# A fused vision-transformer tower: fp16 graph channels split on GpSimd, fp16 gate logits, three steps moved

## The chip, the cores and the metric

One core of a Trainium2 chip. The metric is the device time of one execution in microseconds (us). Engines: PE (TensorE matmul; PEld is its weight load), DVE (VectorE), ACT (ScalarE), POOL (GpSimd), SP (SyncE, which only issues DMAs here). A queue name with q (SPq, POOLq) is an engine's sequencer or DMA queue.

## The reference, cut to what matters

64 images go through a tokenizer (shifted patches, an image-wide norm, a convolution) to 170 tokens of 128 channels each, the first one a constant token. Then:

```
h = h + graph(layernorm(h))
h = h + ffn(layernorm(h))

graph(x):  g   = A x                          # normalized adjacency over the 128 channels
           h_c = relu(g * W1[c] + b1[c])      # c = 0..3, four "graph channels"
           out = plain-weight @ x + sum_c M_c @ h_c + constant   # M_c: A, W2 and Wp folded into one 128x128 matrix
ffn(x):    causal attention, 2 heads of 64 with l2-normalized q and k, projection to y
           gate = softmax(y @ gate_W + gate_b)                   # 8 experts
           out  = sum_e gate[e] * (gelu(y @ W1[e] + b1[e]) @ W2[e] + b2[e])   # hidden 512
```

## The kernel before, in words

**Layout.** Activations lie with the 128 channels on the partitions and tokens along the free axis. The 64 images make 16 groups of 4, so a group has T = 680 columns, worked as two halves of TH = 340 (one PSUM bank each, a "pair" of banks per buffer) or, where tokens lie on the partitions, as 8 tiles of 85. A large SBUF tile, `area`, is cut by hand into buffers: `dev`, `sq`, `h1` (4 x 680 fp32), `xh`, `qs`, `kb`, `sqq`, `part_h`, `part_l`, `hid`, `hh`, `hl`, `gbc` (the gate, broadcast), `tmp`, `y32`, `yh`, `yl` and others. The profile names all of them `area`; all PSUM is `pair`.

**Precision.** Most products are made of fp16 halves: a value x is kept as hi = fp16(x) and lo = fp16(x - hi), and a product takes three fp16 passes (hi hi, hi lo, lo hi), as in `of_xn` (L762), `of_hx`, `experts_in` (L965) and `experts_out` (L983). The four graph channels (L816, `both` at L757), the gate's logits (L957 to 963) and the attention products are fp32, which PE runs as two instructions for each matmul in the source.

**Order.** Each engine runs its own program, written out by hand; semaphores tie them. After a prologue (tokenizer, sums over images, weight preparation, the first steps of groups 0 and 1) the program goes through the groups: attention(g), then ffn(g), with PE, ACT and DVE looping. ffn(g) is 35 slots: slot s does experts_in(s) for s < 32 (8 experts, 4 chunks of hidden each) and experts_out(s - 3), `LAG` = 3. In a slot ACT makes gelu in fp32 (L620) and, for three chunks of four, again in fp16 as the high part (L625); DVE casts the fourth (L1393) and subtracts for the low part (L1395). After every fourth experts_out DVE weighs the expert (L1408: two instructions of 340 columns, PSUM times `gbc` into `tmp`), which is called weigh(e) here, and POOL adds `tmp` to the output in DRAM by DMA (L459). The slots in which weigh(e) stands on DVE are 6, 10, ... 34, ahead of that slot's subtraction.

The work of the following groups is threaded into these slots by tables: `LN2_SLOTS` (second LayerNorm of g+1: var2 and roots2 in slot 1, hx in slot 3, cast and hx_lo in slot 4), `GATE_SLOTS`, `QK_SLOTS` (queries and keys of g+1) and `EARLY_SLOTS` (first LayerNorm and graph input of g+2: fix0 in slot 5 and fix1 in slot 6 on DVE, tok_hi in 11, ... edges in 28 on PE, relu0 to relu3 in 28 to 31 on ACT, L548). In each slot an engine first does the expert's part and then these steps; on PE they stand between experts_in(s) and experts_out(s - 3). In slots 32 and 33 PE makes the scores of g+1, DVE their maxima (L1295) and the bias from them (`nbias`, L1298), ACT the exponentials (L584). POOL has nothing between its DMAs but one subtraction per group (`tokens_lo`, L419), and in group 0 the hi and lo split of the experts' weights (L425, L427).

attention(g) on PE: `plain` and channel 0 of the graph of g+1, values (which wait for weigh(7) of the group before, as it reads the same PSUM), channel 1, turns of the probabilities of images 0 and 1, channel 2, weighted sums, turns and sums in alternation (L904, L916), channel 3, projections to y (L923), and the mean of the second LayerNorm. DVE normalises the probabilities of the four images (L1303, L1310) and copies what PE turned (L1329, L1317), then adds the graph's result to the tokens (`h2`, L1263), takes the deviation (`dev2`, L1268) and splits y (`y_parts`, L1323 and L1325). At the end PE makes the gate's logits from the fp32 y (L961): 8 tiles, y as the stationary operand and the 8 columns of gate_W moving. DVE adds the bias (L1354) and goes on to the softmax over experts (L1357 to L1373) with a tanh on ACT (L613) in between. experts_in(0) follows on PE, after `yl_ready`.

Of the kernel before, what the change touches and what calls it, by code (L numbers as in the profile page):

```python
# [22 lines left out]
F16 = mybir.dt.float16  # L23
# [11 lines left out]
D = 128  # L35
# [27 lines left out]
EARLY_SLOTS = {"fix0": 5, "fix1": 6, "fix2": 8, "fix3": 9, "tok_hi": 11, "mean": 18, "dev": 17, "sq": 19,  # L63
# [39 lines left out]
def vit_tower(nc, first1, first0, cells1, cells0, pack_a, pack_b, edge, w1, w2, out):  # L103
    with ExitStack() as ctx:
# [35 lines left out]
        gate_ws, gate_bs, b2_s = packs["gate_w"], packs["gate_b"][0:QC, :], packs["b2"]  # L140

# [15 lines left out]
        gcn_m = sb("gcn_m", [128, 4 * D])  # L157
        gcn_c = sb("gcn_c", [128, 1])
# [52 lines left out]
        dev, sq, h1 = take(T), take(T), take(4 * T)  # L211
        sqk, fix = h1[:, 0:T], h1[:, T:T + NB * NP * NP]
        xh, qs, kb, sqq = (take(T) for _ in range(4))
        xh_h, xh_l = take(T // 2).bitcast(F16), take(T // 2).bitcast(F16)
# [49 lines left out]
        g_ps, h1_ready, gcn_ps, h2_ready = map(sem, ("g_ps", "h1_ready", "gcn_ps", "h2_ready"))  # L264
        mean2_ps, dev2_ready, sq2_ready, var2_ps = map(sem, ("mean2_ps", "dev2_ready", "sq2_ready", "var2_ps"))
# [124 lines left out]
        def _(pool):  # L390
# [29 lines left out]

            def split(e):
                pool.wait_ge(w_in[e], 32)
                for k, (hi, lo) in enumerate(((w1h, w1l), (w2h, w2l))):
                    w, src = slice(e * FF, (e + 1) * FF), staged[e][k]
                    pool.tensor_copy(hi[:, w], src).then_inc(whi_done, 1)  # L425
                    pool.wait_ge(whi_done, 2 * e + k + 1)
                    pool.tensor_tensor(lo[:, w], src, hi[:, w], ALU.subtract).then_inc(wlo_done, 1)  # L427
# [42 lines left out]
        def _(act):  # L470
# [65 lines left out]
            def early(g, step):  # L536
# [63 lines left out]
            def attention(g, later, ahead):  # L600
# [11 lines left out]
                act.wait_ge(lg_step, 3 * (g + 1))  # L612
# [26 lines left out]
            def chain(n):  # L639
                for step in steps_in(FIRST_0, n):  # L640
                    early(0, step)
                for step in steps_in(GRAPH_0, n):
                    graph(0, step)
                for step in steps_in(QK_0, n):
                    queries_keys(0, step)
                for step in steps_in(FIRST_1, n):
                    early(1, step)
# [35 lines left out]
        def _(pe):  # L683
# [127 lines left out]
            def graph(g, step):  # L811
# [4 lines left out]
                if step in range(4):  # L816
                    last = both(gcn_m[:, step * D:(step + 1) * D], two(h1[:, step * T:(step + 1) * T]),
                                start=False, stop=(step == 3))
                    if step == 3:
                        last.then_inc(gcn_ps, 1)  # L820
# [183 lines left out]
            def ffn(g, ahead):  # L1004
                for slot in range(SLOTS + LAG):
                    if slot < SLOTS:
                        experts_in(g, slot)
                        for step in steps_in(LN2_SLOTS, slot):
                            graph(g + 1, step)
# [9 lines left out]
                    if slot >= LAG:  # L1019
                        experts_out(g, slot - LAG)  # L1020

            def chain(n):
                for step in steps_in(FIRST_0, n):
                    early(0, step, later=False)
                for step in steps_in(GRAPH_0, n):
                    graph(0, step)
# [35 lines left out]
        def _(dve):  # L1062
            v = nc.vector
            def prepare(p):
# [36 lines left out]
                if p in (7, 8, 9):  # L1101
# [3 lines left out]
                    v.tensor_tensor(lo[:, :], src, hi[:, :], ALU.subtract).then_inc(split_step, 1)  # L1105
                if p == 7:
# [224 lines left out]
            def attention(g, later, ahead):  # L1331
# [16 lines left out]
                if ahead:  # L1348
# [9 lines left out]
                dve.wait_ge(lg_step, 3 * g + 2)  # L1358
# [169 lines left out]
```

## Time and profile before

| what | value |
| --- | --- |
| median of 3 runs | 1547.23 us (1546.29 to 1547.5) |
| profiled execution, its own time | 1546.54 us |
| its span on the core | 1544.4 us |
| PE busy | 1480.5 us, 96% |
| DVE busy | 1214.5 us, 79% |
| ACT busy | 1083.9 us, 70% |
| POOL busy | 192.8 us, 12% |
| granted TensorE clock, mean | 0.984 |

Busy time is the union of an engine's instructions. Matmuls overlap in the pipeline, so a group's mean duration is longer than the distance from one to the next; that distance is what the chain of waits shows. A bracket at the end of a row in a timeline gives the engine's idle time before the instruction and what released it. Line numbers are those of this kernel.

### The profile page before, as it was taken

The numbers are of one execution on the slowest core, as the hardware profiler recorded it, in microseconds if no ns is written. First come the engines' busy times: TensorE is split into PE (matmuls) and PEld (weight loads), VectorE is DVE, ScalarE is ACT, GpSimd is POOL, SyncE is SP. The second block draws the span as 40 slices with busy tenths as digits, with TensorE's granted clock in tenths as the row PEclk, the third lists the DMA queues.
The fourth block names the chain that finished last, engine by engine and source line by source line (L and its number), as shares of the span: only waits on it lengthen the run. The fifth ranks groups of instructions, "written<-read, shape, count | busy, mean of one in ns | idle before, by whom it ended". The sixth has DMA issues, their size and how long they took to land.

```text
span 1544.4 us, 31017 instructions
## 1 busy us (share of the span) xinstructions
PE 1480.5 (96%) x10879; PEld 1016.1 (66%) x10879; DVE 1214.5 (79%) x2567; ACT 1083.9 (70%) x1861; POOL 192.8 (12%) x223
## 2 busy tenths in 40 slices
PE   6898899999999999999999999999999999999998
PEld 4554666666666666666666666666666667667665
DVE  6768798878788787878788787888788787877765
ACT  5232577777777777786777777786777777777756
POOL 1134042010101010110101010110101010100101
PEclk9999899999999999999999999999999999999989
DMA  7866053333323242433233242433333242434334
GB/s 242 200 149 145 1 164 46 100 45 100 45 77 68 28 116 37 104 44 102 40 95 50 37 107 36 109 45 100 45 97 46 56 85 34 110 44 104 52 92 55
DMA packets 40339, 125.54 MB, mean 81 GB/s; under 512 B 5744, under 2 KB 5744, under 8 KB 38128
## 3 DMA queue, kind: packets, MB, share of 16 engines
q0 software_dynamic: 22464, 55.81, 26.0%
q1 hardware_dynamic: 17696, 69.28, 12.5%
q8 instruction: 19, 0.31, 0.1%
q14 instruction: 16, 0.13, 0.0%
q10 hardware_dynamic: 144, 0.01, 0.0%
HBM read 68.98 MB, written 50.48 MB: 77 GB/s over the span
## 4 chain that ended last, share of the span: by engine, by line
PE 67%; DVE 22%; issue 6%; ACT 4%; DVEq 1%; DMA 1%; POOLq 0%; ACTq 0%
PE pair L998 21%; PE pair L979 17%; PE pair L759 10%; DVE area L1395 6%; PE pair L746 4%; PE pair L916 3%; PE pair L904 2%; DVE root_t L1230 2%; PE pair L889 2%; DVE area L1408 2%; DVE area L1393 2%; PE pair L923 2%; PE pair L840 1%; PE pair L787 1%; PE pair L871 1%
## 5 line engine op out<-in xcount | busy, mean ns | idle before, releaser
L620 ACT ACTIVATE area<-pair,pack_b_sb 128x680 f32<-128x680 f32 x512 | 422.4, 828 | 219.6 <-PE pair L979 215.0
L1395 DVE TENSOR_TENSOR area<-area 128x680 f16<-128x680 f32 x512 | 445.5, 873 | 142.9 <-ACT area L625 138.2
L998 PE MATMUL pair<-area,ws 128*128 128x340 f16 x3072 | 527.2, 307 | 13.0 <-DVE area L1408 12.0
L979 PE MATMUL pair<-area,ws 128*128 128x340 f16 x3072 | 526.3, 308 | 0.4 <-ACT area L625 0.4
L998 PEld LDWEIGHTS pair<-area,ws 128*128 128x128 f16 x3072 | 286.8, 98 | 171.3 <-DVE area L1408 44.7
L979 PEld LDWEIGHTS pair<-area,ws 128*128 128x128 f16 x3072 | 297.3, 98 | 143.6 <-ACT area L625 0.5
L625 ACT ACTIVATE area<-pair,pack_b_sb 128x680 f16<-128x680 f32 x384 | 316.0, 823 | 0.0
L459 POOL DMA_DIRECT2D tower_out<-area x128 | 109.5, 855 | 1215.0 <-DVE area L1408 1162.9
L1408 DVE SCALAR_TENSOR_TENSOR area<-pair,pack_b_sb,area 128x340 f32<-128x340 f32 x256 | 134.0, 565 | 15.6 <-PE pair L998 15.3
L584 ACT ACTIVATE area<-pair,nbias,root 85x85 f32<-85x85 f32 (+1 forms) x256 | 112.3, 466 | 3.0 <-DVE nbias L1298 3.0
L746 PE MATMUL pair<-area,pack_a_sb 128*128 128x392 f32 (+1 forms) x260 | 96.0, 514 | 17.5 <-DVE area L1217 14.4
L746 PEld LDWEIGHTS pair<-area,pack_a_sb 128*128 128x128 f32 x260 | 50.9, 206 | 54.6 <-DVE area L1217 26.6
L759 PE MATMUL pair<-area,gcn_m 128*128 128x340 f32 x256 | 86.6, 462 | 0.0
L1393 DVE CAST area<-area 128x680 f16<-128x680 f32 x128 | 66.8, 522 | 20.6 <-ACT area L620 14.5
L548 ACT ACTIVATE area<-pair,pack_b_sb 128x680 f32<-128x680 f32 x64 | 59.1, 933 | 15.9 <-PE pair L759 15.3
L1217 DVE TENSOR_TENSOR area<-area,pack_a_sb 128x728 f32<-128x728 f32 x65 | 61.7, 996 | 0.3 <-PE pair L746 0.3
L598 ACT ACTIVATE area<-pair 128x340 f32<-128x340 f32 x32 | 14.5, 453 | 64.0 <-PE pair L923 64.0
L1310 DVE TENSOR_SCALAR area<-area,rs 85x85 f32<-85x85 f32 (+1 forms) x256 | 55.7, 278 | 2.3
L584 ACT ACTIVATION_READ_ACCUMULATOR area<-pair,nbias,root 85x1 f32 x256 | 55.2, 215 | 0.0
L528 ACT ACTIVATE ht<-pair 128x392 f32<-128x392 f32 (+1 forms) x26 | 19.8, 871 | 50.2 <-PE pair L746 50.2
L1317 DVE COPY area<-pair 85x510 f32<-85x510 f32 x64 | 42.4, 681 | 16.0 <-PE pair L904 16.0
L759 PEld LDWEIGHTS pair<-area,gcn_m 128*128 128x128 f32 x256 | 44.9, 192 | 13.9 <-issue 0.5
(209 smaller groups left out, 1634.4 us busy)
## 6 DMA issues: line engine op xcount, KB each, us to landing
tower_out<-area POOLq DMA_DIRECT2D x128, 340.0 KB, 4.6
area<-gate_scratch SPq DMA_DIRECT2D x16, 1360.0 KB, 10.0
area<-gate_scratch SPq DMA_DIRECT2D x16, 1020.0 KB, 7.2
area<-cells SPq DMA_DIRECT2D x16, 392.0 KB, 5.3
area<-cells POOLq DMA_DIRECT2D x14, 392.0 KB, 6.6
area<-area POOLq DMA_DIRECT2D x14, 392.0 KB, 4.8
tower_out<-ht SPq DMA_DIRECT2D x16, 340.0 KB, 2.3
area<-gate_scratch SPq DMA_DIRECT2D x16, 340.0 KB, 4.6
```

The costliest lines, as they stand in the source:

```text
L459: pool.dma_start(out[:, g * T:(g + 1) * T], tmp[e % 2], accum_op=ALU.add).then_inc(out_done, 16)
L584: nc.scalar.activation(probs[:, b * SCORE + o0:b * SCORE + o0 + w], score_ps_at(b)[:, h, c * QC:c * QC + w], ACT.Exp, bias=nbias[:, n:n + ...
L620: nc.scalar.activation(two(hid[slot % NHID]), halves(hid_ps[slot % 2]), ACT.Gelu_apprx_tanh, bias=col(COL_B1 + slot)).then_inc(hid_ready, 1)
L625: nc.scalar.activation(two(hh[slot % NPART]), halves(hid_ps[slot % 2]), ACT.Gelu_apprx_tanh, bias=col(COL_B1 + slot)).then_inc(hhi_act, 1)
L746: last = mm(cells_ps(p, j), conv_w[:, shift * D:(shift + 1) * D], xg[n % XG][:, c0 * BZ:c1 * BZ], start=(shift == 0), stop=(shift == SHIFT ...
L759: last = mm(fr_ps[:, j, 0:TH], lhs, rhs[:, j, :], start=start, stop=stop)
L979: last = mm(hid_ps[slot % 2][:, j, 0:TH], lhs[:, w], rhs[:, j * TH:(j + 1) * TH], start=(i == 0), stop=(i == 2))
L998: last = mm(eo_ps[:, j, 0:TH], lhs[:, w], rhs[:, j * TH:(j + 1) * TH], start=(m % CH == 0 and i == 0), stop=(m % CH == CH - 1 and i == 2))
L1217: v.tensor_tensor(xg[n % XG].rearrange("p (j b) -> p j b", b=BZ), src[:, c0 * BZ:(c0 + NP) * BZ].rearrange("p (j b) -> p j b", b=BZ), gv, ...
L1393: v.tensor_copy(hh[slot % NPART], hid[slot % NHID]).then_inc(hhi_dve, 1)
L1395: v.tensor_tensor(hl[slot % NPART], hid[slot % NHID], hh[slot % NPART], ALU.subtract).then_inc(hlo_ready, 1)
L1408: v.scalar_tensor_tensor(tmp[e % 2][:, j * TH:(j + 1) * TH], eo_ps[:, j, 0:TH], b2_s[:, e:e + 1], gbc[:, e * T + j * TH:e * T + (j + 1) * ...
```

## The change

Four edits.

1. **Graph channels** (groups 2 to 15). ACT writes the four ReLU outputs as fp32 into four buffers that are free at that time (`xh`, `sqq`, `dev`, `sq`). POOL makes hi and lo of each (`relu_parts`: a copy and a subtraction of 128x680) into the space of `h1`, channels 0 and 1 after expert 5's output DMA and channels 2 and 3 after expert 6's. PE does each channel as three fp16 passes over two halves, with the matrix `gcn_m` split once into hi and lo by POOL in the prologue. Groups 0 and 1 keep the fp32 form.
2. **Gate logits.** gate_W is split once into hi and lo side by side (16 columns, on DVE in the prologue). For each tile PE multiplies y's high part with the 16 columns and y's low part with the 8 high ones. The tiles go by halves of 4, each in front of the matching half of experts_in(0), after that half's `yl_ready`. DVE first adds the two columns of each expert from PSUM (a reduction), then the bias, in place.
3. **Second LayerNorm's cast** on PE, in slot 4: behind experts_out(1) instead of ahead of it.
4. **fix0 and fix1** on DVE: slots 6 and 7 instead of 5 and 6.

The diff, cut to its core:

```diff
-EARLY_SLOTS = {"fix0": 5, "fix1": 6, ...
+EARLY_SLOTS = {"fix0": 6, "fix1": 7, ...
...
+        gate_hl = sb("gate_hl", [128, 2 * E], F16)
+        gcn_h, gcn_l = (sb(n, [128, 4 * D], F16) for n in ("gcn_h", "gcn_l"))
+        h1_h, h1_l = (h1[:, 2 * n * T:2 * (n + 1) * T].bitcast(F16) for n in range(2))
+        relu = (xh, sqq, dev, sq)
...
 # gpsimd
+            def relu_parts(g, c):
+                half = slice(c * T, (c + 1) * T)
+                pool.wait_ge(h1_ready, 4 * g + c + 1)
+                pool.tensor_copy(h1_h[:, half], relu[c]).then_inc(relu_hi, 1)
+                pool.wait_ge(relu_hi, 4 * (g - 2) + c + 1)
+                pool.tensor_tensor(h1_l[:, half], relu[c], h1_h[:, half], ALU.subtract).then_inc(relu_lo, 1)
...
+            pool.wait_ge(dve_prep, PREP_DVE)
+            pool.tensor_copy(gcn_h[:, :], gcn_m[:, :]).then_inc(gcn_split, 1)
+            pool.wait_ge(gcn_split, 1)
+            pool.tensor_tensor(gcn_l[:, :], gcn_m[:, :], gcn_h[:, :], ALU.subtract).then_inc(gcn_split, 1)
...
             def weigh(g, later=True, ahead=True):
...
+                    if e in (E - 3, E - 2) and ahead:
+                        for c in range(2):
+                            relu_parts(g + 2, 2 * (e - E + 3) + c)
 # scalar
-                    nc.scalar.activation(two(h1[:, c * T:(c + 1) * T]), halves(fr_ps), ACT.Relu,
+                    dst = relu[c] if later else h1[:, c * T:(c + 1) * T]
+                    nc.scalar.activation(two(dst), halves(fr_ps), ACT.Relu,
 # tensor
-                if step in range(4):
+                if step in range(4) and later:
+                    w, src = slice(step * D, (step + 1) * D), slice(step * T, (step + 1) * T)
+                    pe.wait_ge(gcn_split, 2)
+                    pe.wait_ge(relu_lo, 4 * (g - 2) + step + 1)
+                    both(gcn_h[:, w], two(h1_h[:, src]), start=False, stop=False)
+                    both(gcn_h[:, w], two(h1_l[:, src]), start=False, stop=False)
+                    last = both(gcn_l[:, w], two(h1_h[:, src]), start=False, stop=(step == 3))
+                if step in range(4) and not later:
                     last = both(gcn_m[:, step * D:(step + 1) * D], two(h1[:, step * T:(step + 1) * T]),
                                 start=False, stop=(step == 3))
...
-                pe.wait_ge(pt_ready, NB * (g + 1))
-                for t in range(TILES):
-                    if t % NB == 0:
-                        pe.wait_ge(y_ready, 2 * g + t // NB + 1)
-                    last = mm(eo_ps[0:QC, 0, t * E:(t + 1) * E], y32[:, t * QC:(t + 1) * QC], gate_ws,
-                              start=True, stop=True)
+            def logits(g, j):
+                if j == 0:
+                    pe.wait_ge(pt_ready, NB * (g + 1))
+                pe.wait_ge(yl_ready, 2 * g + j + 1)
+                for t in range(j * NB, (j + 1) * NB):
+                    c, y = 2 * t * E, slice(t * QC, (t + 1) * QC)
+                    mm(eo_ps[0:QC, 0, c:c + 2 * E], yh[:, y], gate_hl[:, :], start=True, stop=False)
+                    last = mm(eo_ps[0:QC, 0, c:c + E], yl[:, y], gate_hl[:, 0:E], start=False, stop=True)
                 last.then_inc(logit_ps, 1)
...
             def experts_in(g, slot):
...
                     if slot == 0:
-                        pe.wait_ge(yl_ready, 2 * g + j + 1)
+                        logits(g, j)
...
             def ffn(g, ahead):
...
                         for step in steps_in(LN2_SLOTS, slot):
-                            graph(g + 1, step)
+                            if step != "cast":
+                                graph(g + 1, step)
...
                     if slot >= LAG:
                         experts_out(g, slot - LAG)
+                    if slot == LN2_SLOTS["cast"]:
+                        graph(g + 1, "cast")
 # vector
+                if p == 9:
+                    v.tensor_copy(gate_hl[:, 0:E], gate_ws).then_inc(split_step, 1)
+                    dve.wait_ge(split_step, 9)
+                    v.tensor_tensor(gate_hl[:, E:2 * E], gate_ws, gate_hl[:, 0:E], ALU.subtract).then_inc(split_step, 1)
...
-                dve.wait_ge(logit_ps, g + 1)
+                dve.wait_ge(logit_ps, 2 * (g + 1))
                 lg3 = lg[:, :].rearrange("p (t e) -> p t e", e=E)
-                v.tensor_tensor(lg3, eo_ps[0:QC, 0, 0:TILES * E].rearrange("p (t e) -> p t e", e=E),
-                                gate_bs.unsqueeze(1).broadcast_to([QC, TILES, E]), ALU.add).then_inc(lg_step, 1)
-                dve.wait_ge(lg_step, 3 * g + 1)
+                v.tensor_reduce(lg3, eo_ps[0:QC, 0, 0:2 * TILES * E].rearrange("p (t n e) -> p t e n", n=2, e=E),
+                                AX.X, ALU.add).then_inc(lg_step, 1)
+                dve.wait_ge(lg_step, 4 * g + 1)
+                v.tensor_tensor(lg3, lg3, gate_bs.unsqueeze(1).broadcast_to([QC, TILES, E]), ALU.add).then_inc(lg_step, 1)
```

The counts that later waits on `lg_step` look for go from 3 to 4 per group.

## Rows read from the trace of the kernel before

Times are us from the span's start unless marked ns.

**Rows 1.** Page, part 4: shares of the chain that ended last.

```profile
PE 67%; DVE 22%; issue 6%; ACT 4%; DVEq 1%; DMA 1%; POOLq 0%; ACTq 0%
```

**Rows 2.** Chain in order of time, one steady group: start, us, what.

```profile
936.68 0.87 PE pair L759 x6
...
951.17 1.34 PE pair L871 x24
...
954.62 1.18 PE pair L759 x4
```

**Rows 3.** Timeline of DVE, 959 to 979: start, us, line, tiles [idle before, releaser].

```profile
964.15 0.51 DVE L1325 TENSOR_TENSOR area<-area 128x340 f16<-128x340 f32 x1
964.61 0.22 DVE L1354 TENSOR_TENSOR lg<-pair,pack_b_sb 85x64 f32<-85x64 f32 x1
...
977.63 0.39 DVE L1241 SCALAR_TENSOR_TENSOR area<-conv_u,img,conv_b 128x169 f32<-128x169 f32 x1
...
978.54 1.04 DVE L1408 SCALAR_TENSOR_TENSOR area<-pair,pack_b_sb,area 128x340 f32<-128x340 f32 x2
```

**Rows 4.** Timeline of PE, 962 to 980.

```profile
963.09 1.48 PE L961 MATMUL pair<-pack_b_sb,area 128*85 128x8 f32 x16
...
971.93 0.80 PE L787 MATMUL pair<-ident,root 85*128 85x85 f32 x8 [0.59 <-DVE root L1234]
...
979.16 1.09 PE L998 MATMUL pair<-area,ws 128*128 128x340 f16 x6 [0.35 <-DVE area L1408]
```

**Rows 5.** Two POOL lines: count, ns min/median/max, first and last start.

```profile
L419 POOL TENSOR_TENSOR area<-ht,area x14: 1466/1470/1476, 216.0 to 1335.0; 128x680 f16<-128x680 f32 x14
...
L425 POOL CAST ws<-stage_sb x16: 602/889/1485, 99.7 to 233.7; 128x512 f16<-128x512 f32 x16
```

**Rows 6.** Timeline of DVE, 937 to 958.5: slots 29 to 34 and softmax.

```profile
940.90 0.87 DVE L1395 TENSOR_TENSOR area<-area 128x680 f16<-128x680 f32 x1 [1.91 <-ACT area L625]
...
943.15 0.87 DVE L1395 TENSOR_TENSOR area<-area 128x680 f16<-128x680 f32 x1 [0.42 <-ACT area L625]
...
945.39 0.87 DVE L1395 TENSOR_TENSOR area<-area 128x680 f16<-128x680 f32 x1 [1.38 <-ACT area L625]
...
947.58 1.28 DVE L1295 TENSOR_REDUCE mx<-pair 85x4 f32<-85x340 f32 x2
948.90 0.16 DVE L1298 SCALAR_TENSOR_TENSOR nbias<-mx,root 85x8 f32<-85x8 f32 x1
949.01 1.05 DVE L1408 SCALAR_TENSOR_TENSOR area<-pair,pack_b_sb,area 128x340 f32<-128x340 f32 x2
...
951.32 0.17 DVE L1303 RECIPROCAL rs<-sm 85x4 f32<-85x4 f32 x1 [0.28 <-ACT area L584]
...
957.05 0.69 DVE L1317 COPY area<-pair 85x510 f32<-85x510 f32 x1 [0.28 <-PE pair L904]
...
958.25 0.68 DVE L1317 COPY area<-pair 85x510 f32<-85x510 f32 x1 [0.52 <-PE pair L904]
```

**Rows 7.** Timeline of all engines, 990 to 993.2.

```profile
990.84 1.47 POOL L419 TENSOR_TENSOR area<-ht,area 128x680 f16<-128x680 f32 x1 [1.45 <-ACT area L539]
...
990.95 1.41 DVE L1230 SCALAR_TENSOR_TENSOR root_t<-root 85x32 f32<-85x32 f32 x1
...
992.84 0.19 DVE L1230 SCALAR_TENSOR_TENSOR root_t<-root 85x32 f32<-85x32 f32 x1
```

**Rows 8.** Timeline of DVE in group 0, 207 to 227.5.

```profile
209.26 1.04 DVE L1408 SCALAR_TENSOR_TENSOR area<-pair,pack_b_sb,area 128x340 f32<-128x340 f32 x2
...
221.51 2.60 DVE L1395 TENSOR_TENSOR area<-area 128x680 f16<-128x680 f32 x2
```

**Rows 9.** Timeline of all engines, 937 to 944.

```profile
937.59 0.92 ACT L548 ACTIVATE area<-pair,pack_b_sb 128x680 f32<-128x680 f32 x1
...
943.03 0.84 POOL L459 DMA_DIRECT2D tower_out<-area  x1 [6.72 <-DVE area L1408]
```

**Rows 10.** Stretch of the last attention stage: us, busy by engine, PEclk, DMA share.

```profile
1450.00:1480.00 30.00, 26.11 (x194) 18.57 (x192) 18.55 (x48) 16.68 (x46) 1.78 (x2) 0.76 0.22 32
```

More of the change, by code:

```diff
@@ L62 @@
             "cast": 16, "kn": 15}
-EARLY_SLOTS = {"fix0": 5, "fix1": 6, "fix2": 8, "fix3": 9, "tok_hi": 11, "mean": 18, "dev": 17, "sq": 19,
+EARLY_SLOTS = {"fix0": 6, "fix1": 7, "fix2": 8, "fix3": 9, "tok_hi": 11, "mean": 18, "dev": 17, "sq": 19,
                "var": 21, "root0": 21, "root1": 21, "root2": 22, "cast": 25, "xn": 24, "xn_lo": 25, "edges": 28,
@@ L264, in vit_tower @@
         g_ps, h1_ready, gcn_ps, h2_ready = map(sem, ("g_ps", "h1_ready", "gcn_ps", "h2_ready"))
+        relu_hi, relu_lo, gcn_split = map(sem, ("relu_hi", "relu_lo", "gcn_split"))
         mean2_ps, dev2_ready, sq2_ready, var2_ps = map(sem, ("mean2_ps", "dev2_ready", "sq2_ready", "var2_ps"))
@@ L534, in var_evac, with early @@
                                      bias=eps[0:QC, at:at + 1], scale=scale).then_inc(var_out[kind], 1)
-            def early(g, step):
+            def early(g, step, later=True):
                 if step == "tok_hi":
@@ L611, in attention @@
                     graph(g + 1, "sq2")
-                act.wait_ge(lg_step, 3 * (g + 1))
+                act.wait_ge(lg_step, 4 * (g + 1))
                 nc.scalar.activation(lge[:, :], lg[:, :], ACT.Tanh, scale=0.5).then_inc(lge_ready, 1)
@@ L640, in chain @@
                 for step in steps_in(FIRST_0, n):
-                    early(0, step)
+                    early(0, step, later=False)
                 for step in steps_in(GRAPH_0, n):
@@ L646, in chain @@
                 for step in steps_in(FIRST_1, n):
-                    early(1, step)
+                    early(1, step, later=False)
             sums_first()
@@ L809, in early, with graph @@
                     of_xn(adj_h[:, :], adj_l[:, :]).then_inc(g_ps, 1)
-            def graph(g, step):
+            def graph(g, step, later=True):
                 if step == "plain":
@@ L815, in graph @@
                     of_xn(plain_h[:, :], plain_l[:, :], stop=False)
-                if step in range(4):
+                if step in range(4) and later:
[6 more added lines that the diff above has]
+                if step in range(4) and not later:
                     last = both(gcn_m[:, step * D:(step + 1) * D], two(h1[:, step * T:(step + 1) * T]),
                                 start=False, stop=(step == 3))
-                    if step == 3:
-                        last.then_inc(gcn_ps, 1)
+                if step == 3:
+                    last.then_inc(gcn_ps, 1)
                 if step == "mean2":
@@ L933, in graph_of @@
                         for step in steps:
-                            graph(g + 1, step)
+                            graph(g + 1, step, later)
                 if not later:
@@ L1008, in ffn @@
                         for step in steps_in(LN2_SLOTS, slot):
-                            graph(g + 1, step)
+                            if step != "cast":
+                                graph(g + 1, step)
                         for step in steps_in(GATE_SLOTS, slot):
@@ L1025, in chain @@
                 for step in steps_in(GRAPH_0, n):
-                    graph(0, step)
+                    graph(0, step, later=False)
                 for step in steps_in(QK_0, n):
@@ L1350, in attention @@
                 y_parts(g, 1)
-                dve.wait_ge(logit_ps, g + 1)
+                dve.wait_ge(logit_ps, 2 * (g + 1))
                 lg3 = lg[:, :].rearrange("p (t e) -> p t e", e=E)
-                v.tensor_tensor(lg3, eo_ps[0:QC, 0, 0:TILES * E].rearrange("p (t e) -> p t e", e=E),
-                                gate_bs.unsqueeze(1).broadcast_to([QC, TILES, E]), ALU.add).then_inc(lg_step, 1)
-                dve.wait_ge(lg_step, 3 * g + 1)
+                v.tensor_reduce(lg3, eo_ps[0:QC, 0, 0:2 * TILES * E].rearrange("p (t n e) -> p t e n", n=2, e=E),
+                                AX.X, ALU.add).then_inc(lg_step, 1)
+                dve.wait_ge(lg_step, 4 * g + 1)
+                v.tensor_tensor(lg3, lg3, gate_bs.unsqueeze(1).broadcast_to([QC, TILES, E]), ALU.add).then_inc(lg_step, 1)
+                dve.wait_ge(lg_step, 4 * g + 2)
                 v.tensor_reduce(gm[:, 0:TILES], lg3, AX.X, ALU.max).then_inc(lg_step, 1)
-                dve.wait_ge(lg_step, 3 * g + 2)
+                dve.wait_ge(lg_step, 4 * g + 3)
                 v.tensor_tensor(lg3, lg3, gm[:, 0:TILES].unsqueeze(2).broadcast_to([QC, TILES, E]),
```

## The prediction, made before any run of the changed kernel

> **What bounds the kernel now.** I read the chain of waits first, then the timeline of each engine through one steady group (the one whose attention stage begins at 949 us). The shares of the chain say that PE sets two thirds of the time and DVE over a fifth [rows 1], so a saving of PE is worth only what the stage it lies in lets through. The chain in order of time gives PE's prices: a run of six fp16 matmuls of 340 columns takes 0.87 us, the four fp32 halves of one graph channel 1.18, and 24 fp16 matmuls of 128 columns 1.34 [rows 2]. The group then falls into three parts. From weigh(7) (949.0) to the split of y (964.15) PE and DVE run neck and neck. From there to weigh(0) at 978.54 DVE alone is the chain: split of y, the gate's chain, slots 0 to 5, the LayerNorm and fix0 stand back to back [rows 3], and PE, which has less to do there, ends by waiting for that weigh(0) (0.35 us idle before 979.16) [rows 4]. After it PE is mostly full. The pattern returns every 86.1 us: 13 intervals between 216.0 and 1335.0 [rows 5].
>
> **Graph channels on PE.** Four channels of 1.18 become four of 0.87 [rows 2]: 0.31 x 4 = 1.24 us of PE less per group, in the 14 attention stages that take the split form (group 2 on). Not all of it can arrive. DVE works from weigh(7) at 949.01 to the fourth normalise, which ends at 957.05 - 0.28 = 956.77, with one idle of 0.28 in between, before 951.32 [rows 6]. The fourth image's turn of probabilities can't start before that, so its copy (958.25 now, after 0.52 of idle) comes at most about 0.5 earlier; channel 3 behind it saves its own 0.31. With DVE unmoved, that is -0.82 per group.
>
> **ReLU split on GpSimd.** ScalarE's four ReLUs keep their length and only write elsewhere. New are four copies and four subtractions on POOL. The subtraction has its twin: a 128x680 TENSOR_TENSOR of the same types takes 1.47 [rows 5]. The copy at 512 columns takes 0.60 at its shortest [rows 5], so about 0.8 at 680: 2.25 per channel, 9 us per group. POOL has the time, but it does not work beside DVE. While that POOL operation ran, a DVE operation of two SBUF operands, 0.19 us long otherwise, took 1.41 and ended with it [rows 7]; the pair stands all 14 times. In group 0, two of DVE's subtractions beside POOL's weight copies took 2.60, where each is 0.87 elsewhere [rows 6, 8]. A weigh, which has one operand in PSUM, kept its length (1.04 for two beside POOL, 1.05 without) [rows 6, 8]. So each POOL operation takes its turn with DVE's SBUF work, and I carry that through the stretch:
>
> ReLU 0 ends at 938.5 [rows 9]; POOL then copies and subtracts until 941.2, and slot 29's low part (940.90) runs 0.3 late, to 942.0. Channel 1 takes 942.0 to 944.25; slot 30's low part (943.15) ends at 945.0, 1.0 late. POOL issues its DMA (0.84) [rows 9] and copies channel 2 until 945.95; slot 31's (945.39) ends at 946.75. Subtraction 2 runs until 948.15, beside the first maxima, which read PSUM and go on; the small nbias behind them has two SBUF operands and waits for it. Channel 3 fills 948.2 to 950.55, while the second maxima (1.28) end at 949.45; the second nbias waits again, and weigh(7) starts at 950.55, not at 949.01: 1.5 us late [rows 6]. Behind weigh(7) on DVE stand the four normalises and the copies, and PE's values wait for it too. The low parts themselves cost nothing: experts_out reads them three slots later, and DVE had up to 1.9 us of idle before them [rows 6]. On POOL's own queue the wait for a ReLU holds back expert 6's output DMA, from 943.0 to 944.3 [rows 9], and expert 7's behind it; their buffers are written again by the next group's weighs, some 30 us later, so nobody waits.
>
> Of the 1.5, 0.28 goes into the idle before 951.32; the fourth normalise ends near 958.0. PE, early by then, starts the fourth turn at about 958.1, some 0.6 later than now, and channel 3 gives 0.31 back: +0.3 per group. Bounds: -0.82 if POOL's work were hidden, +0.65 if slot 31's low part gets ahead of channel 2 (0.4 later again). The Trainium skill (SBUF - State Buffer, "Who interferes with whom") counts a tensor_scalar in a two-port mode among the operations that contend, which would hold normalise as well; no row here shows one beside POOL, and in my order POOL is done by then. I take +0.3, as the contention is measured for each kind of operation that stands in the way: 14 x 0.3 = 4.2.
>
> **Gate logits.** The 16 fp32 matmuls (1.48) run beside DVE's split of y today, and the bias add starts as the split ends (964.61 against 964.15 + 0.51) [rows 3, 4]. The new ones read that split: for the second half PE starts after 964.66, runs 8 small fp16 matmuls and then releases DVE. At the nearest fp16 row, 1.34 / 24 = 0.056 each [rows 2], that is 0.45, and some 0.2 for the last to come through and the signals (a run of six has 1.09 in the timeline, 0.87 in the chain) [rows 2, 4]: 0.7. DVE has the added reduction too, 128 numbers from PSUM; the add over 64 takes 0.22 [rows 3], so about 0.3. Sum +1.0 on the part where DVE is the chain; bounds 0.75 (matmuls at half the price, reduction at 0.22) and 1.3 (at the fp32 price). ScalarE's tanh and first gelu move by as much, off the path: DVE stays behind them. On PE slot 0's second half and slot 1 queue behind the new wait, and ScalarE's gelus need them, but those come after the tanh anyway. SP's broadcast of the gate follows DVE's copy and leaves 1.0 later, with slots 2 to 5 still between it and weigh(0).
>
> The Trainium skill (TensorE: Matmul & The Clock Gate, "Back-to-back issue gap") gives about 81 ns per weight load and matmul at 128 columns in a sustained stream. The trace has 56 at that width, and the measurement decides; by the page's figure the logits would cost 0.2 us more per group, an estimate of 3 us over the run.
>
> **fix0 and the cast.** fix0 stands between slot 5's low part and weigh(0): 978.54 - 977.63 = 0.91 [rows 3]. In slot 6 it goes behind weigh(0), so weigh(0) is 0.9 earlier on DVE; fix1 follows it, into idle time. The roots come 1.0 later, so the cast alone would make PE late. Behind experts_out(1) (0.87) the cast's wait, 0.59 now [rows 4], is filled; without that move PE and not DVE would come last at 979. I give it 0 by itself. Logits and fix0 together: +0.1 in the 14 groups that have a fix, 1.4; in the last two nothing is taken back, 2 x 1.0 = 2.0.
>
> **Start.** Two small DVE operations and POOL's split of the 128x512 matrix, about 0.6 + 1.47 x 512 / 680 = 1.7 [rows 5], beside a convolution in which PE is mostly the bound: between 0 and 2.2, taken as 0.5.
>
> **Sum.** 4.2 + 1.4 + 2.0 + 0.5 = +8.1. The profiled execution took 1546.54 (span 1544.4), 0.7 below the median of the runs and inside their spread: 1554.6, say 1555. No change is what lies within 0.2%, 3.1 us, about what a measurement of this kernel can tell.
>
> **Rivals.**
> *POOL is covered.* If DVE's idle time before the low parts (1.9, 0.4 and 1.4 us) took up the waits, so that weigh(7) stayed at 949.0, the seam gives its -0.82: 14 x (-0.82 + 0.1) + 2.5 = -7.6, 1539, faster. For: that idle is there [rows 6]. Against: two POOL operations fall behind the maxima, where DVE has no idle. It turns to this side where weigh(7) is less than about 1.0 late.
> *Half and half.* If nbias slips in between channel 3's copy and its subtraction, weigh(7) is 0.8 late, the seam gives about -0.25: 14 x (-0.15) + 2.5 = +0.4, 1547, no change. The order of arrival at the two engines decides, within 0.4 us.
> *The gate's chain has slack.* If the logits cost DVE only half of what I price while fix0 still gives 0.9, each group gains 0.5 there: 8.1 - 16 x 0.5 = 0.1, 1547, no change. Against: the chain shows DVE without a break worth the name there, and PE waiting at its end [rows 4].
> *The clock falls.* In 1450 to 1480 us, with the last attention stage in it, which has no graph work, the granted clock averaged 0.76 [rows 10]: 30 x 0.24 x 2 = 14 us at 1.2 GHz instead of 2.4, and PE had waited in it (26.1 of the 30 us busy). The changed stage has less for PE and new waits; if the clock fell in a third of the groups, each for some 7 us of PE's work at half speed, that is 5 x 3.5 = 17 more, 1572; in all of them far more.
>
> **How the numbers follow.** Forecast 0.49 (its own range 1550.5 to 1566, from the bounds of seam and logits); POOL covered 0.26; half and half 0.13; slack in the gate's chain 0.04; clock 0.08. Faster is the covered case, 0.26; same 0.13 + 0.04 = 0.17; slower 0.49 + 0.08 = 0.57. The range 1540 to 1567 leaves out the clock's case and the lower half of the covered one, about 2 in 10.
>
> **What would show it.** Right: DVE's nbias of over 1 us beside POOL's subtractions, weigh(7) 1.2 us further from weigh(6), 0.6 to 0.8 of idle before the gate's first operation, and from that to weigh(0) 0.6 less than now, a group's period of 86.4. Wrong: nbias at 0.17 and a period below 86.0 (covered); a granted clock below 1 between 262 and 1400 us; PE idle before 979 with weigh(0) long done (the cast, not DVE).

## The result, and the profile after

The changed kernel takes 1542.25 us (median of 17 runs, 1537.48 to 1545.02), the kernel before 1546.84 beside it (17 runs); the ratio is 0.9972, with a 95% interval of 0.9961 to 0.9982. It is faster by 0.28%, where slower by 0.5% was forecast; the time lies within the prediction's wide range (1540 to 1567), between its rivals "covered" (1539) and "half and half" (1547), but on the other side of no change. The profiled execution took 1542.88, with a span of 1540.7.

Page of the kernel after: part 1, part 4 (shares of the chain), and one row of part 5.

```profile
PE 1462.2 (95%) x10991; PEld 994.6 (65%) x10991; DVE 1238.6 (80%) x2585; ACT 1082.8 (70%) x1861; POOL 329.9 (21%) x337
...
PE 59%; DVE 22%; issue 9%; ACT 7%; DMA 2%; DVEq 1%; ACTq 0%; POOLq 0%
...
L431 POOL TENSOR_TENSOR area<-area 128x680 f16<-128x680 f32 x56 | 89.7, 1601 | 4.6
```

PE's share of the chain fell from 67% to 59% [rows 1]: its busy time fell by 18.3 us and the span by 3.7, so it idles 78.5 us where it idled 63.9. The 56 subtractions on POOL take 1.60 us in the mean, where the undisturbed twin took 1.47 [rows 5]: they meet DVE.

**The seam.** The same stage as in [rows 6], on DVE of the kernel after. It runs some 1.9 us earlier here (slot 29's low part at 938.98, not 940.90).

```profile
938.98 0.98 DVE L1434 TENSOR_TENSOR area<-area 128x680 f16<-128x680 f32 x1 [1.90 <-ACT area L645]
939.88 1.04 DVE L1447 SCALAR_TENSOR_TENSOR area<-pair,pack_b_sb,area 128x340 f32<-128x340 f32 x2
941.23 1.62 DVE L1434 TENSOR_TENSOR area<-area 128x680 f16<-128x680 f32 x1 [0.31 <-ACT area L645]
943.47 0.95 DVE L1434 TENSOR_TENSOR area<-area 128x680 f16<-128x680 f32 x1 [0.62 <-ACT area L645]
944.35 1.27 DVE L1332 TENSOR_REDUCE mx<-pair 85x4 f32<-85x340 f32 x2
945.65 0.16 DVE L1335 SCALAR_TENSOR_TENSOR nbias<-mx,root 85x8 f32<-85x8 f32 x1
945.75 1.28 DVE L1332 TENSOR_REDUCE mx<-pair 85x4 f32<-85x340 f32 x2
947.06 0.96 DVE L1335 SCALAR_TENSOR_TENSOR nbias<-mx,root 85x8 f32<-85x8 f32 x1
947.95 1.04 DVE L1447 SCALAR_TENSOR_TENSOR area<-pair,pack_b_sb,area 128x340 f32<-128x340 f32 x2
```

POOL of the kernel after, the same stretch: copies are L429, subtractions L431, channel by channel.

```profile
939.82 0.75 POOL L429 CAST area<-area 128x680 f16<-128x680 f32 x1 [0.58 <-ACT area L568]
940.65 1.48 POOL L431 TENSOR_TENSOR area<-area 128x680 f16<-128x680 f32 x1
942.07 0.85 POOL L475 DMA_DIRECT2D tower_out<-area  x1
942.67 1.02 POOL L429 CAST area<-area 128x680 f16<-128x680 f32 x1
943.77 1.98 POOL L431 TENSOR_TENSOR area<-area 128x680 f16<-128x680 f32 x1
945.71 0.74 POOL L429 CAST area<-area 128x680 f16<-128x680 f32 x1
946.53 1.47 POOL L431 TENSOR_TENSOR area<-area 128x680 f16<-128x680 f32 x1
```

Read the two side by side. Slot 30's low part (941.23) lasts 1.62 in place of 0.87 and does its own 0.87 once channel 1's subtraction, recorded until 942.13, lets go. Channel 2's subtraction (943.77) lasts 1.98 in place of 1.47: now POOL waits for slot 31's low part. The maxima keep their 1.27 beside it. The first nbias (945.65) has its normal 0.16, since channel 2's subtraction is just over; the second (947.06) stands 0.80 behind channel 3's, and weigh(7) behind it.

**The gate's part.** DVE of the kernel after, answering to [rows 3]: end of the y split, the gate's first operations, weigh(0), fix0's first half behind it.

```profile
961.90 0.51 DVE L1362 TENSOR_TENSOR area<-area 128x340 f16<-128x340 f32 x1
963.00 0.29 DVE L1391 TENSOR_REDUCE lg<-pair 85x64 f32<-85x128 f32 x1 [0.58 <-PE pair L992]
963.32 0.22 DVE L1394 TENSOR_TENSOR lg<-lg,pack_b_sb 85x64 f32<-85x64 f32 x1
...
976.34 1.05 DVE L1447 SCALAR_TENSOR_TENSOR area<-pair,pack_b_sb,area 128x340 f32<-128x340 f32 x2
...
978.08 0.39 DVE L1278 SCALAR_TENSOR_TENSOR area<-conv_u,img,conv_b 128x169 f32<-128x169 f32 x1
```

PE of the kernel after, answering to [rows 4]: the first and last logit matmul of the second half, the products behind them, the cast (L807) and the product after weigh(0).

```profile
962.47 0.21 PE L991 MATMUL pair<-gate_hl,area 128*85 128x16 f16 x1 [0.72 <-DVE area L1362]
...
962.78 0.18 PE L992 MATMUL pair<-gate_hl,area 128*85 128x8 f16 x1
962.82 1.46 PE L1009 MATMUL pair<-area,ws 128*128 128x340 f16 x9
...
970.66 0.78 PE L807 MATMUL pair<-ident,root 85*128 85x85 f32 x8
...
976.97 1.09 PE L1028 MATMUL pair<-area,ws 128*128 128x340 f16 x6 [0.22 <-DVE area L1447]
```

DVE now idles 0.58 before the gate's first operation, and the added reduction sets the bias add back by 0.32. The cast has no idle before it any more, and PE still ends by waiting for weigh(0).

**A group, cut at five DVE events.** Each number is a difference of DVE starts or ends as in the rows above, a mean over groups 3 to 13 of the profiled execution: a = end of the y split to the gate's first operation, b = from there to weigh(0), c = weigh(0) to weigh(6), d = weigh(6) to weigh(7), e = weigh(7) to the end of the next y split. The seam is c + d + e. The last columns are the median of all runs and the ratio of the runs to those of the kernel before on the same chip, with its interval (the kernel before had 1546.2 to 1546.9 each time). That ratio differs from the quotient of the two medians by up to 0.14%.

```
kernel                   a      b      c     d     e    group    us       ratio (95%)
before                -0.05  13.93  49.18  7.32  15.65  86.03  1546.84
after                  0.58  13.35  49.31  8.07  14.47  85.77  1542.25  0.9972 (0.9961-0.9982)
graph_alone           -0.05  13.93  49.30  8.07  14.47  85.72  1541.34  0.9964 (0.9950-0.9979)
logits_alone           0.58  14.25  49.18  7.44  15.53  86.98  1561.80  1.0110 (1.0087-1.0133)
logits_back           -0.05  13.03  49.30  8.07  14.47  84.82  1529.33  0.9899 (0.9879-0.9920)
no_split               0.58  13.35  49.18  7.43  14.73  85.28  1536.87  0.9949 (0.9929-0.9969)
fix_back               0.58  14.25  49.31  8.07  14.47  86.68  1555.11  1.0050 (1.0035-1.0065)
cast_back              0.58  13.35  49.64  8.07  14.47  86.11  1548.00  1.0006 (0.9992-1.0020)
c2_early               0.58  13.34  49.31  7.32  14.73  85.29  1536.33  0.9922 (0.9898-0.9945)
late_0_6               0.58  13.35  49.31  8.61  14.47  86.32  1550.16  1.0017 (1.0003-1.0031)
c2_early_logits_back  -0.05  13.03  49.30  7.31  14.74  84.33  1521.95  0.9840 (0.9817-0.9862)
```

From before to after, c + d + e falls by 0.30 (+0.13 + 0.75 - 1.18) and a + b rises by 0.05 (+0.63 - 0.58). The 13 intervals from group 1 to group 14 sum to 1118.24 before and 1114.85 after: -3.39 of the -3.7 in span. The prediction counted 14 stages; the fourteenth lies in group 0's interval.

### The profile page after: what moved, and what is told of

Read it like the earlier page. It is cut to its first block, busy times and chain, and to the rows that moved or that the text cites. A ratio compares the mean times of both kernels' runs of the same rounds, so it can differ in the third digit from the quotient of the medians.

```text
span 1540.7 us, 31400 instructions
## 1 busy us (share of the span) xinstructions
PE 1462.2 (95%) x10991; PEld 994.6 (65%) x10991; DVE 1238.6 (80%) x2585; ACT 1082.8 (70%) x1861; POOL 329.9 (21%) x337
## 4 chain that ended last, share of the span: by engine, by line
PE 59%; DVE 22%; issue 9%; ACT 7%; DMA 2%; DVEq 1%; ACTq 0%; POOLq 0%
PE pair L1009 18%; PE pair L1028 18%; PE pair L779 6%; DVE area L1434 4%; PE pair L766 4%; DVE area L1447 3%; ACT area L645 3%; PE pair L943 3%; PE pair L931 3%; DVE mx L1332 2%; ACT area L640 2%; DVE root_t L1267 2%; PE pair L807 2%; DVE area L1347 2%; PE pair L950 2%
## 5 line engine op out<-in xcount | busy, mean ns | idle before, releaser
L1434 DVE TENSOR_TENSOR area<-area 128x680 f16<-128x680 f32 x512 | 458.2, 898 | 128.7 <-ACT area L645 124.1
L766 PE MATMUL pair<-area,pack_a_sb 128*128 128x392 f32 (+1 forms) x260 | 92.7, 499 | 17.5 <-DVE area L1254 14.4
L431 POOL TENSOR_TENSOR area<-area 128x680 f16<-128x680 f32 x56 | 89.7, 1601 | 4.6
L1432 DVE CAST area<-area 128x680 f16<-128x680 f32 x128 | 66.8, 522 | 20.3 <-ACT area L640 13.5
L429 POOL CAST area<-area 128x680 f16<-128x680 f32 x56 | 49.8, 888 | 39.5 <-ACT area L568 39.5
L931 PE MATMUL pair<-ident,area 85*85 85x85 f32 x384 | 43.1, 257 | 14.3 <-DVE area L1366 14.3
```

Source lines behind the costliest of these rows:

```text
L431: pool.tensor_tensor(h1_l[:, half], relu[c], h1_h[:, half], ALU.subtract).then_inc(relu_lo, 1)
L766: last = mm(cells_ps(p, j), conv_w[:, shift * D:(shift + 1) * D], xg[n % XG][:, c0 * BZ:c1 * BZ], start=(shift == 0), stop=(shift == SHIFT ...
L931: last = tr(eo_ps[0:QC, b % 2, n * QC:(n + 1) * QC], probs[:, b * SCORE + n * QC:b * SCORE + (n + 1) * QC], ident[0:QC, 0:QC])
L1434: v.tensor_tensor(hl[slot % NPART], hid[slot % NHID], hh[slot % NPART], ALU.subtract).then_inc(hlo_ready, 1)
```

## The experiments

Theory T1, as it stood before these runs, was read from this trace: POOL's queue ended about 0.6 us earlier than the prediction laid it, so only one nbias was caught, weigh(7) came 0.87 late and not 1.5, and TensorE's saving outweighs that. The logits still cost what was forecast, and fix0's move pays for them. T1's account of which operation escaped is put right below, under late_0_6 and in the steps. "Beside after" is the difference of medians.

### The parts alone

The graph channels alone; against the kernel after, the rest is taken back:

```diff
-"fix0": 6, "fix1": 7,
+"fix0": 5, "fix1": 6,
...
-            def logits(g, j):
...
+                for t in range(TILES):
+                    last = mm(eo_ps[0:QC, 0, t * E:(t + 1) * E], y32[:, t * QC:(t + 1) * QC], gate_ws,
+                              start=True, stop=True)
...
-                            if step != "cast":
-                                graph(g + 1, step)
+                            graph(g + 1, step)
```

> The kernel before with the graph channels' part alone: three fp16 passes, ReLU outputs split on GpSimd; the gate's logits, fix0 and the cast as before. T1 (the trace of after: weigh(7) late by 0.75 to 0.87 us, TensorE's 1.18 us back behind it, seam -0.30 us in each of some 14 groups): 1542 to 1544 us beside 1546.8, -3 to -5. Rival R1 (the prediction's own layout, weigh(7) late by 1.5 us, seam +0.3): 1550 to 1552, +3 to +5. Rival R2 (the graph part costs nothing at the seam and the whole gain of TensorE arrives, -0.8 a group): 1535 to 1537.

Measured: 1541.34, -5.0 beside its own runs of the kernel before (1546.37), 0.7 under the range that was expected. The seam is -0.31, weigh(7) as in the kernel after. T1 stands; R1 and R2 don't.

The logits alone; against the kernel before:

```diff
+                    mm(eo_ps[0:QC, 0, c:c + 2 * E], yh[:, y], gate_hl[:, :], start=True, stop=False)
+                    last = mm(eo_ps[0:QC, 0, c:c + E], yl[:, y], gate_hl[:, 0:E], start=False, stop=True)
...
+                v.tensor_reduce(lg3, eo_ps[0:QC, 0, 0:2 * TILES * E].rearrange("p (t n e) -> p t e n", n=2, e=E),
+                                AX.X, ALU.add).then_inc(lg_step, 1)
```

> The kernel before with the gate's logits in fp16 by halves alone: fix0, cast and the graph channels as before. T1 (wait for the y split 0.63 us and one more reduction 0.31 us stand on the path in each of 16 groups, and nothing gives them back since fix0 stays): 1560 to 1563 us beside 1546.8, +13 to +16. Rival R3 (the gate's chain has slack, or TensorE's shorter logits give it back): 1547 to 1551, under +5.

Measured: 1561.80, +15.4. a grows by 0.63 and b by 0.32, with the seam's sum unchanged at 72.15: +0.95 per group. The gate's chain has no slack in these groups.

The kernel after with the old logits:

```diff
-                        logits(g, j)
+                        pe.wait_ge(yl_ready, 2 * g + j + 1)
```

(and the fp32 loop as above, without the added reduction).

> The kernel after with the fp32 logits of before, all else as after. T1 (the 0.94 us of wait and reduction leave the path in each group, fix0's new place keeps its 0.9 us gain): 1527 to 1530 us, -12 to -15 beside after. Rival R3 (the gate's chain has slack): 1540 to 1543, within 3 us of after. Rival R4 (the fix0 move gains only because the gate's first operation now waits for the y split, so that its gain goes with the wait): 1541 to 1544.

Measured: 1529.33, -12.9 beside after. b falls from 13.93 in the kernel before to 13.03: fix0's move is worth 0.90 by itself, which is its 0.91 of [rows 3]. R3 and R4 fall.

### What pays for the logits

fix0 and fix1 in their old slots:

```diff
-"fix0": 6, "fix1": 7,
+"fix0": 5, "fix1": 6,
```

> The kernel after with fix0 and fix1 back in slots 5 and 6, all else as after. T1 (fix0 ahead of weigh(0) stands on the path; its move is what pays for the logits): from the gate's first operation to weigh(0) 14.2 to 14.3 us, not 13.35, and 1553 to 1557 us, +11 to +14 beside after. Rival R6 (TensorE comes last at weigh(0) anyway, fix0 lies in idle time): within 3 us of after.

Measured: 1555.11, +12.9 beside after, b at 14.25. T1 stands.

The cast ahead of slot 1's products again:

```diff
-                            if step != "cast":
-                                graph(g + 1, step)
+                            graph(g + 1, step)
...
-                    if slot == LN2_SLOTS["cast"]:
-                        graph(g + 1, "cast")
```

> The kernel after with the cast of the second LayerNorm's roots ahead of slot 4's and slot 1's products again. T1 (the prediction's step: the roots come 0.6 to 1.0 us later than before, TensorE stands for them and then comes last at weigh(0)): from the gate's first operation to weigh(0) 13.6 to 14.2 us, not 13.35, and +4 to +12 us beside after. Rival R7 (the wait is made up by TensorE before weigh(0), the cast's place is worth nothing): within 2 us of after.

Measured: 1548.00, +5.8 beside after: inside T1's range, but not where T1 looked: b stays at 13.35, and the loss is in c, +0.33. PE of this kernel shows the wait, and the product after weigh(0) in the last line:

```profile
973.48 1.03 PE L1009 MATMUL pair<-area,ws 128*128 128x340 f16 x6
975.20 0.80 PE L807 MATMUL pair<-ident,root 85*128 85x85 f32 x8 [0.69 <-DVE root L1268]
975.83 1.03 PE L1028 MATMUL pair<-area,ws 128*128 128x340 f16 x6
...
981.91 1.03 PE L1028 MATMUL pair<-area,ws 128*128 128x340 f16 x6
```

PE stands 0.69 for the roots. weigh(0), which starts at 980.89 in this trace, is not late by it, but PE is: the product behind weigh(0) comes 1.02 after its start and without idle, where in the kernel after it comes 0.63 after it and PE had waited 0.22. The distance from weigh(0) to weigh(1) grows from 8.65 to 8.98.

### What holds weigh(7)

POOL's work cut to 2 of the 680 columns, TensorE's kept (so the graph channels' products are left out of the result):

```diff
-                half = slice(c * T, (c + 1) * T)
+                half = slice(c * T, c * T + 2)
...
-                    both(gcn_h[:, w], two(h1_h[:, src]), start=False, stop=False)
+                    both(gcn_h[:, w], two(h1_d[:, :]), start=False, stop=False)
```

> The kernel after in which GpSimd copies and subtracts only 2 of the 680 columns of each ReLU channel, and TensorE's three passes read a constant fp16 tile instead of the halves (so the graph channels' products from the third group on are left out of the result; the number and shape of TensorE's instructions stay). T1 (what the seam still loses is VectorE held up beside GpSimd's four subtractions): weigh(7) follows weigh(6) by 7.2 to 7.4 us, not 8.07; seam -0.8 to -1.0 a group, 1534 to 1537 us, -6 to -9 beside after. Rival R5 (weigh(7) is late from the ReLU outputs or from TensorE's order, not from GpSimd): within 2 us of after.

Measured: 1536.87, in the range of times, though with -5.4 beside after it is short of the -6 to -9; seam -0.81, d at 7.43 (0.03 over what was expected). Against the kernel after, weigh(7) comes 0.77 earlier in c + d, but e grows by 0.26: TensorE sets the end here. The chain of this kernel has PE at 74% and DVE at 15%, and in the seam of the group followed here it stays on PE from 934.91 to 956.36, with no piece elsewhere over 0.04. The shares, and four pieces of that stretch (start, us, what):

```profile
PE 74%; DVE 15%; issue 6%; ACT 4%; DMA 1%; DVEq 0%; ACTq 0%; POOLq 0%
...
946.13 0.87 PE pair L781 x6
947.00 0.04 issue
947.04 1.19 PE pair L933 x12
948.23 0.87 PE pair L781 x6
```

POOL's queue set back to about where the prediction laid it (channel 2's copy starts 1.19 after the transfer, not 0.60):

```diff
+                if c == 2:
+                    pool.tensor_copy(pause[:, :], relu[c][:, 0:512])
                 pool.tensor_copy(h1_h[:, half], relu[c]).then_inc(relu_hi, 1)
```

> The kernel after with one more copy on GpSimd (512 columns of channel 2's output into a tile that nobody reads, some 0.56 us by the 0.75 us of a copy of 680) ahead of channel 2's copy, so that GpSimd's queue stands where the prediction laid it, about 0.6 us later than it ran. T1 (the prediction's step from GpSimd's queue to VectorE was right, only the queue's end was mis-sized): the first nbias takes 0.5 to 0.8 us in place of 0.16, weigh(7) follows weigh(6) by 8.5 to 8.8 us in place of 8.07, seam +0.1 to +0.4 in place of -0.3, 1548 to 1552 us, over the kernel before. Rival R9 (the first nbias slips in between again, or TensorE's share sets the end): weigh(7) at 8.0 to 8.2 and 1541 to 1544.

Measured: 1550.16, +0.17% (0.03 to 0.31) over the kernel before; d at 8.61 and the seam +0.24. So the sizes are T1's, and 0.6 us of POOL's time turns the sign. The way there is not T1's: the first nbias is not the one held. DVE of this kernel:

```profile
949.27 1.50 DVE L1437 TENSOR_TENSOR area<-area 128x680 f16<-128x680 f32 x1 [0.62 <-ACT area L648]
950.69 1.27 DVE L1335 TENSOR_REDUCE mx<-pair 85x4 f32<-85x340 f32 x2
951.99 0.16 DVE L1338 SCALAR_TENSOR_TENSOR nbias<-mx,root 85x8 f32<-85x8 f32 x1
952.10 1.28 DVE L1335 TENSOR_REDUCE mx<-pair 85x4 f32<-85x340 f32 x2
953.41 0.96 DVE L1338 SCALAR_TENSOR_TENSOR nbias<-mx,root 85x8 f32<-85x8 f32 x1
954.30 1.04 DVE L1450 SCALAR_TENSOR_TENSOR area<-pair,pack_b_sb,area 128x340 f32<-128x340 f32 x2
```

POOL of this kernel (the added copy is L431):

```profile
947.88 0.85 POOL L478 DMA_DIRECT2D tower_out<-area  x1
948.47 0.88 POOL L431 CAST pause<-area 128x512 f16<-128x512 f32 x1
949.07 0.97 POOL L432 CAST area<-area 128x680 f16<-128x680 f32 x1
950.12 1.97 POOL L434 TENSOR_TENSOR area<-area 128x680 f16<-128x680 f32 x1
```

Slot 31's low part is held by channel 2's copy (recorded until 950.04), 1.50 in place of 0.95, and everything behind it on DVE moves by that. Channel 2's subtraction waits for that low part in turn, so the two engines stay in step and the first nbias meets the same gap as before. This is the wait that the prediction had laid here: slot 31's low part ending at 946.75, where it ended at 946.26 in the kernel before.

Channel 2 put ahead of the sixth output's transfer:

```diff
-                        for c in range(2):
-                            relu_parts(g + 2, 2 * (e - E + 3) + c)
+                        for c in (range(3) if e == E - 3 else (3,)):
+                            relu_parts(g + 2, c)
```

> The kernel after with GpSimd's copy and subtraction of channel 2 ahead of the sixth output's accumulating transfer, channel 3 alone behind it; nothing else. T1 (weigh(7) is late because the last subtraction, 946.5 to 948.0, stands in the way of the second nbias at 947.06): the last subtraction ends 0.6 to 1.0 us earlier, the second nbias takes 0.15 to 0.4 us in place of 0.96, weigh(7) follows weigh(6) by 7.3 to 7.6 us in place of 8.07, and 1534 to 1538 us, -4 to -8 beside after. Rival R8 (the sum of GpSimd's sharing with VectorE counts, wherever it falls, or the later transfer holds up the next output): weigh(7) at 7.9 to 8.2, within 2 us of after or slower.

Measured: 1536.33, -5.9 beside after; d is 7.32, as before the change, and the second nbias takes 0.29. Its group, 85.29, is as long as that of the kernel without POOL's work, 85.28. But the last subtraction does not end earlier. POOL of this kernel:

```profile
940.25 2.13 POOL L431 TENSOR_TENSOR area<-area 128x680 f16<-128x680 f32 x1
942.32 0.86 POOL L475 DMA_DIRECT2D tower_out<-area  x1
942.91 1.03 POOL L429 CAST area<-area 128x680 f16<-128x680 f32 x1
944.03 1.48 POOL L431 TENSOR_TENSOR area<-area 128x680 f16<-128x680 f32 x1
```

DVE of this kernel:

```profile
940.18 0.87 DVE L1434 TENSOR_TENSOR area<-area 128x680 f16<-128x680 f32 x1 [0.62 <-ACT area L645]
...
943.69 0.29 DVE L1335 SCALAR_TENSOR_TENSOR nbias<-mx,root 85x8 f32<-85x8 f32 x1
943.91 1.05 DVE L1447 SCALAR_TENSOR_TENSOR area<-pair,pack_b_sb,area 128x340 f32<-128x340 f32 x2
...
945.08 1.10 DVE L1347 TENSOR_SCALAR area<-area,rs 85x85 f32<-85x85 f32 x4
```

Counted from slot 31's low part (940.18 here, 943.47 in the kernel after), the last subtraction begins at +3.85, where the kernel after has it at +3.06: it is later. What helps is the order: the transfer and the last copy now stand beside the second maxima, the second nbias falls between copy and subtraction, and the subtraction runs beside weigh(7), which keeps its 1.05. The first normalises pay 0.23 (1.10 for four, where 0.87 is normal). So T1's cause holds, the second nbias behind the last subtraction, while the way that it expected the gain to come is wrong.

Both together, the kernel after with this order and the old logits:

> The kernel after with channel 2's split moved ahead as above and the fp32 logits of before. T1 (the two add): 1522 to 1525 us, -17 to -20 beside after and -4 to -7 beside the kernel with the fp32 logits alone. Rival R8: 1528 to 1531, no better than the fp32 logits alone.

Measured: 1521.95, ratio 0.9840: the best of all here, 1.6% under the kernel before, and just past the range that was expected (-20.3 beside after, -7.4 beside the old logits alone). A group is 0.49 shorter than with the old logits alone, and c2_early's is 0.48 shorter than that of the kernel after: the two add.

## Why the prediction was wrong, step by step

- **Graph channels on TensorE.** The size came out, in part by luck: -0.82 was the bound with weigh(7) unmoved, and without POOL's work the seam is -0.81. The reason given, that DVE's fourth normalise holds the fourth image's turn, is not what that kernel shows. Its fourth normalise ends at 950.66, and the turn follows at 951.00 behind other work of PE. By the chains of the two kernels the four channels save 1.22 in that stretch, and 0.42 goes into the first turns (1.19, where they took 0.91) and into the sums and small waits about them.
- **ReLU split on GpSimd.** The step that failed. The kind of loss was right: copies and subtractions take turns with DVE's operations of two SBUF operands, PSUM readers go on, weigh(7) is late. The size was not: weigh(7) is 0.88 late (c + d) and not 1.54, so the seam is -0.30 and not +0.3. The largest part of the miss is slot 31's low part: the prediction let channel 2's copy hold it by 0.49 (946.75 against 945.39 + 0.87), and it lost 0.08. The first nbias lost nothing for 0.10, the second 0.80 for 0.95. The queue was laid end to end by recorded lengths. The rows show three pieces of slack in that: the copy behind the transfer starts 0.60 after it (942.07, 942.67), not 0.84; DVE gets through some 0.14 before the recorded end of a POOL operation (the second nbias, 0.16 long, ends at 948.02, so it began at 947.86; the subtraction is recorded until 948.00); and channel 1 started 0.26 sooner (939.82 against 942.0 less the 1.92 between the traces). So channel 2's copy was over at 943.69 by the record, where the layout had 944.03 in these times, and slot 31's low part, there at 943.47, hardly met it; channel 2's subtraction ended at 945.75, where the layout had 946.23, so that the first nbias at 945.65 got through. With the queue set back by 0.6, slot 31's low part loses 0.63, weigh(7) is 1.42 late, the seam is +0.24 and the kernel slower than before: the sign hung on that. The way from a late weigh(7) to the seam was right, as 0.88 and 1.42 give -0.30 and +0.24.
- **The rival "half and half"** had the seam nearly right (-0.25, weigh(7) 0.8 late) and put its condition at 0.4 us of arrival, but its number is right by luck. It was summed to +0.4 because it carried the start and the last two groups at +2.5. No nbias slipped in between channel 3's copy and its subtraction: the first came ahead of that copy, the second waited out the subtraction, and most of what was gained is slot 31's.
- **Gate logits.** Right: 0.63 of wait and 0.32 of reduction, 0.95 against 1.0, no slack. The Trainium skill (TensorE: Matmul & The Clock Gate, "Back-to-back issue gap") gives about 81 ns for a matmul at 128 columns, where [rows 2] has 56 (1.34 us for 24). These move 16 and 8 columns, and the rows have eight of them in 0.35, from 962.47 to 962.82, so the 0.2 that the prediction estimated on top by that figure did not come.
- **fix0 and the cast.** Right in sum: +0.05 against +0.1. fix0 gives 0.90. The cast's place is worth 0.33, and the reason is the prediction's: with the cast ahead, PE and not DVE comes last at the product behind weigh(0). It shows in the time from weigh(0) to weigh(1), as weigh(0) itself does not wait for TensorE.
- **The rival "the clock falls"** did not come: the mean granted clock is 0.984 before and 0.986 after, and from 262 to 1400 us it is 1.00 (2.4 GHz) in both.
- **The last two groups.** The second step that failed, +2.0 forecast, -0.85 measured: from group 14 to 15 it is 84.29 before and 84.31 after, from there to the end 65.36 and 64.49. In group 14, b grows by 0.32 and the cast's new place gives 0.35 back in c, with no fix0 involved. In the last group the gate waited for TensorE already in the kernel before (a 0.79, now 0.84), whose logits took long there:

```profile
1476.66 2.37 PE L961 MATMUL pair<-pack_b_sb,area 128*85 128x8 f32 x16
```

  These are the 16 matmuls that take 1.48 elsewhere [rows 4], in the stretch of the low clock [rows 10]; b there fell from 11.92 to 11.12, at nearly the same granted clock (0.85 and 0.84 over b). It goes with the logits: logits_alone has 11.08 there, the four kernels here with fp32 logits 11.92 to 12.50, the seven with fp16 ones 11.08 to 11.55, each in one profiled execution. So in the last group the shorter logits gave time back, where the prediction had them cost 1.0.
- **Start.** +0.5 forecast; group 0 begins 2.27 earlier and lasts 2.76 longer, +0.49. Over the eleven kernels here these two vary from 183.65 to 189.46 and from 89.29 to 94.28, also where an edit doesn't touch them, so nothing is read from it.

Against the terms, by the 13 intervals: seam -0.30 x 13 = -3.9 for +4.2; logits and fix0 +0.05 x 13 = +0.65 for +1.4; last groups -0.85 for +2.0; start +0.5 for +0.5. The sum is -3.6, beside the spans' -3.7.

## What to carry to other kernels

Where two engines take turns on a resource, an order laid end to end from recorded lengths was good here to one to three tenths of a microsecond per operation; if the sign hangs on less than that, say so in the chances. Look for the small operation with two SBUF operands that stands in front of a critical one, and place the other engine's work beside operations that don't share with it, here maxima and weighs that read PSUM. And try the parts apart: of the 17.0 us that the kernel after gains with the old logits, the new ones take 12.9 back, since they shorten the engine that has time there and lengthen the one that has none.

## What the runs showed of the hardware

- The turn-taking goes both ways. Beside slot 31's low part POOL's subtraction took 1.97 to 2.13 in place of 1.47; behind POOL's copy that low part took 1.50 in place of 0.95.
- A normalise (TENSOR_SCALAR, one SBUF tile) was held too: four took 1.10 beside the last subtraction, 0.87 without. The Trainium skill (SBUF — State Buffer, "Who interferes with whom") lets a tensor_scalar in a two-port mode contend with GpSimd; the prediction had no row for it, and in this trace it was held; whether it ran in such a mode no run shows.
- POOL's next operation starts 0.59 to 0.60 us after the start of a transfer's issue that is recorded with 0.85 or 0.86.
